# Four-layer graph network: in the attention layer, VectorE splits k directly behind the score maximum

**Profiler page.** The page is one execution under the profiler, slowest core; times in us unless marked ns, Lnnn a source line. Parts: engine busy times, 40 slices in busy tenths (PEclk is TensorE's granted clock), DMA queues, the critical chain, the costliest instruction groups (busy, mean ns, idle before and its releaser), DMA issues. The chain is left out here.

```text
span 3220.6 us, 54279 instructions
## 1 busy us (share of the span) xinstructions
PE 3121.1 (97%) x18528; PEld 1546.2 (48%) x18528; DVE 2652.0 (82%) x5102; ACT 1697.0 (53%) x3155; POOL 1672.0 (52%) x919
## 2 busy tenths in 40 slices
PE   7999999998999999999999999999999999999996
PEld 3444444434555555555555544444444444444442
DVE  5899999997676766766767689999999999999998
ACT  4444444546666666666666445454444444544443
POOL 3566666663333333333333356666666666666665
PEclk9999999999999999999999999999999999999999
DMA  3233333331111101011102232333234333323331
GB/s 134 98 131 131 118 114 121 131 131 43 34 33 66 34 33 34 33 66 33 33 33 73 86 122 109 124 121 129 107 131 149 115 122 122 131 107 128 131 115 69
DMA packets 117813, 304.11 MB, mean 94 GB/s; under 512 B 7008, under 2 KB 91360, under 8 KB 99232
## 3 DMA queue, kind: packets, MB, share of 16 engines
q1 hardware_dynamic: 116064, 299.43, 25.2%
q10 hardware_dynamic: 1600, 2.80, 0.2%
HBM read 250.70 MB, written 51.51 MB: 94 GB/s over the span
## 5 line engine op out<-in xcount | busy, mean ns | idle before, releaser
L1231 DVE SCALAR_TENSOR_TENSOR wts<-vb,ucol,bank 128x512 f32<-128x512 f32 x2304 | 1528.6, 739 | 103.2 <-PE bank L596 92.3
L563 PE MATMUL bank<-wcat,hnT 128*128 128x384 f32 x2304 | 797.0, 492 | 2.3 <-ACT hnT L869 1.7
L593 PE MATMUL bank<-wts,negm 128*32 128x512 f32 x4608 | 674.5, 597 | 14.2 <-DVE wts L1231 14.0
L596 PE MATMUL bank<-wts,negm 128*3 128x512 f32 x4608 | 669.8, 594 | 0.0
L1592 POOL TENSOR_SCALAR hn<-zb,rinv 128x512 f32<-128x512 f32 x384 | 265.6, 693 | 671.8 <-DVE rinv L1376 365.8
L563 PEld LDWEIGHTS bank<-wcat,hnT 128*128 128x128 f32 x2304 | 418.9, 190 | 365.3 <-issue 80.4
L1502 POOL TENSOR_TENSOR o<-o,rcp 128x1536 f32<-128x1536 f32 x46 | 127.9, 2780 | 485.5 <-ACT o L909 485.5
L1384 DVE COPY wts<-bank 128x512 f32<-128x512 f32 x384 | 260.2, 678 | 141.7 <-PE bank L757 140.5
L1082 ACT ACTIVATE zb<-accT,nmax 128x512 f32<-128x512 f32 x384 | 276.1, 719 | 142.8 <-DVE nmax L1368 140.0
L873 ACT ACTIVATE hb<-bank 128x384 f32<-128x384 f32 x192 | 94.2, 490 | 428.9 <-PE bank L563 428.9
L1368 DVE CUSTOM_DVE_ANT_0 accT<-bank,negm 128x512 f32<-128x512 f32 x384 | 263.5, 686 | 58.4 <-PE bank L748 55.0
(11 more groups left out here) (101 smaller groups left out, 4192.8 us busy)
## 6 DMA issues: line engine op xcount, KB each, us to landing
vb<-vd SPq DMA_DIRECT2D x144, 1024.0 KB, 6.3
out<-res SPq DMA_DIRECT2D x64, 768.0 KB, 3.6
xin<-out SPq DMA_DIRECT2D x48, 768.0 KB, 4.8
maskb<-adj_t SPq DMA_DIRECT2D x48, 512.0 KB, 7.2
res<-out SPq DMA_DIRECT2D x16, 768.0 KB, 4.7
xin<-x SPq DMA_DIRECT2D x14, 768.0 KB, 4.6
maskb<-adj SPq DMA_DIRECT2D x16, 256.0 KB, 7.0
vd<-vrow SPq DMA_DIRECT2D x144, 8.0 KB
```

What stands on the lines that cost most here:

```text
L563: last = nc.tensor.matmul(bank[:, 0:D], hnT[:, c, n * P:(n + 1) * P], wcat[:, c, cols], start=c == 0, stop=c == KC - 1)
L593: nc.tensor.matmul(acc[32 * q:32 * q + 32, :], vals[:, s, t, Q * g + q, :], wts[:, v % 2, tt, q, :], start=t == 0, stop=t == NT - 1, tile_ ...
L596: last = nc.tensor.matmul(den[32 * q:32 * q + GROUPS, :], dden[:, s, t, Q * g + q, 2 - g:5 - g], wts[:, v % 2, tt, q, :], start=g == 0 and ...
L1231: last = nc.vector.scalar_tensor_tensor(out=wts[:, v % 2, tt, q, :], in0=vb[:, Q * g + q, :], scalar=ucol[:, s, t, Q * g + q:Q * g + q + 1 ...
```

**Timings so far.**

| | before |
|---|---|
| median of 3 runs | 3226.8 us (3225.07 to 3227.69) |
| the profiled execution: its time, its span | 3222.38 us, 3220.6 us |
| busy: TensorE matmul / VectorE / ScalarE / GpSimd | 97% / 82% / 53% / 52% |
| granted TensorE clock, mean | 0.997 of full speed |

**Computes.**

```python
h = jnp.maximum(_layernorm(x, axis=-1), 0.0)
q = _heads(h @ Wq + bq); k = _heads(h @ Wk + bk); v = _heads(h @ Wv + bv)
scores = jnp.einsum('bhqd,bhkd->bhqk', q, k) / np.sqrt(HEAD_SIZE)
probs = jax.nn.softmax(scores + bias, axis=-1)      # bias: 0 on an edge, else NEG
ctx = jnp.einsum('bhqk,bhkd->bhqd', probs, v)
x = x + ctx.reshape(...) @ Wf + bf
```

**Change tried.** The splits of q and k move out of the shared loop into a helper. Those of q stay where they were, behind the copy of turned probabilities and the residual; those of k are issued directly behind the maximum of the unit. The units themselves, the semaphores and the other engines' programs are the same. The splits of the first graph (`split(i, M_FIRST + u - 2)`) stay where they were.

```diff
+                def splits_of(i, u, prev, nxt, back, kind):
+
+                    n = TASK_AT.get(u - back)
+                    if nxt and n in SPLIT and MTASKS[n][0] == kind:
+                        split(i + 1, n)
+                    n = LATE_AT.get(u - back)
+                    if prev and n in SPLIT and MTASKS[n][0] == kind:
+                        split(i, n)
+
                 def at(i, s, u, prev, nxt):
                     masked(i, s, u)
+
+                    splits_of(i, u, prev, nxt, 2, "k")
                     if u >= 1:
                         invert(i, u - 1)
                     elif prev:
                         invert(i - 1, UNITS - 1)
...
                     if prev and u in OUT_AT:
                         residual(i - 1, OUT_AT[u])
 
-
-                    for back, kind in ((1, "q"), (2, "k")):
-                        if nxt and (TASK_AT.get(u - back) in SPLIT and MTASKS[TASK_AT[u - back]][0] == kind):
-                            split(i + 1, TASK_AT[u - back])
-                        if prev and (LATE_AT.get(u - back) in SPLIT and MTASKS[LATE_AT[u - back]][0] == kind):
-                            split(i, LATE_AT[u - back])
+                    splits_of(i, u, prev, nxt, 1, "q")
```

**Estimate beforehand.** TensorE was taken to set the pace in the middle layer; removing its 1.37 us wait in 15 graphs gives 20.5 us, less 1 us for late hand-overs, so 3207 us, range 3202 to 3216.

**After the run.** Faster: a run takes 0.68% less time than it did.

| | before | after |
|---|---|---|
| median (lowest to highest) | 3225.94 us (3223.12 to 3227.69, 4 runs) | 3203.74 us (3203.45 to 3203.82, 4 runs) |
| the profiled execution: its time, its span | 3222.38 us, 3220.6 us | 3203.76 us, 3202.0 us |

The ratio is 0.9932, with a 95% interval of 0.992 to 0.9944: 22.2 us less by the medians, 18 to 26 us by the interval. The forecast was 3207 us, range 3202 to 3216.

A forecast was written before the change was run, and what follows sets the result against it.

The forecast's parts named there:

- The second v product's wait for the bank is what the change takes away: Middle layer: TensorE's second v product waits for VectorE's low part of the first k, 20.5 us in 15 waits.
- The low part needs only the emptied k, and stood behind something slower: VectorE, first k: the low part can start at 1320.3, not 1321.83, filling 1.85 us idle time before the reciprocal.
- The bank is free when the scores end, so the whole 1.37 us goes; 1 us is taken off for late hand-overs: Scores end at 1322.11 with the bank free: 1.37 us goes in 15 graphs, 20.5 us, less 1 us.
- Reciprocal and copy 0.7 us later, the next maximum 0.7 us sooner, at no cost: VectorE: reciprocal and copy run some 0.7 us later; the next maximum starts earlier, the queue ending 0.7 us earlier.
- The second and the third k bring nothing: Second k: the move fills 1.85 us idle time, no TensorE wait named, nothing counted; third k gains nothing.
- The way to slower, TensorE waiting for copies that fall behind: Copy 1.5 us behind at second and third k, TensorE waits: 45 us less 20, about 3252 us; slower 0.04.
- The size: Middle layer: 15 x 1.37 = 20.5 us gained, less 1 us for late hand-overs; 3207 us predicted.

**Why the prediction was right.**

The main cause is shown: in 15 graphs TensorE waited to write its second v product into the bank that VectorE's low part of the first k (the rest that rounding leaves of it) was still reading. The wait rows show 1.37 us each, 20.5 us in all; after the change no such wait is left. The product starts 1.51 us sooner behind the scores ahead of it, 22.7 us in 15 graphs, and the medians fell by 22.2 us, from 3225.94 to 3203.74.

Point by point:

- **The second v product's wait for the bank is what the change takes away.** Held. It was the longest total among TensorE's waits. Giving that product another bank, with VectorE's order as before, took 3201.47 us against 3227.68: the same gain with no move on VectorE. So the bank made TensorE wait, and not a late maximum or a late exponential.
- **The low part needs only the emptied k, and stood behind something slower.** Held. In the trace before, k was emptied at 1320.29 us and the low part started at 1321.83; VectorE had meanwhile waited 1.85 us at the reciprocal for an exponential. Afterwards the low part starts 0.03 us behind the end of the emptying (1311.02 against 1310.99). The Trainium skill, page "PSUM — Partial Sum Buffer", section "Engine vs sequencer instructions", says that VectorE's queue is strictly first in, first out. This trace agrees: the ready work stood 1.54 us behind the waiting reciprocal and the copy.
- **The bank is free when the scores end, so the whole 1.37 us goes; 1 us is taken off for late hand-overs.** The wait went whole, and the deduction was not needed. The limit was put late, at the modelled end of the scores, 0.71 us behind their start: the product starts before that end. The low part ended at 1312.53 us, the weights of the v product were loaded from 1312.65, and the product started at 1312.68, 0.57 us behind the start of the scores. The first v product, which shows no wait, starts 0.55 us behind its scores. The bank comes free hardly earlier than it is wanted, and each delay of the low part's end counts: with the low part between the reciprocal and the copy, 0.77 us of each wait stayed and the kernel took 3219.49 us.
- **Reciprocal and copy 0.7 us later, the next maximum 0.7 us sooner, at no cost.** Held. Counted from the end of the emptying, the reciprocal started at 0.87 us before and 1.57 us after, and the next maximum at 3.07 us before and 2.38 us after. None of TensorE's waits for the copy or for the scaled probabilities grew (3.5 us and 0.3 us in both).
- **The second and the third k bring nothing.** Held. With these two moved alone the kernel took 3227.63 us against 3227.68 before, though VectorE's waits for the exponential fell from 64.5 to 36.8 us. With the first k moved alone it took 3203.78 us, all of the gain.
- **The way to slower, TensorE waiting for copies that fall behind.** It didn't happen: in the change and with the two later splits moved alone, TensorE's waits for the copy were 3.5 us, as before.
- **The size.** The sum was 15 x 1.37 less 1, 19.5 us, and 3207 us; measured were 22.2 us by the medians and 3203.74 us. The term that was too small is the 1.37 us a graph. Measured from the start of the scores, the second v product came at 2.08 us before and at 0.57 us after: 1.51 us a graph, 22.7 us in all. That is 2.2 us more than the wait rows hold, which count from the modelled end of the scores. The 22.7 us lie within the interval of the ratio, 18 to 26 us. The profiled middle layer shows 21.0 us (1069.8 to 1048.8): after the change 3.4 us of its first graph ran at a granted clock of 0.50, before at 1.00, and that graph's stretch took 1.6 us longer; with the first k moved alone, and no such stretch in the layer, it took 1047.6 us, 22.2 us less than before. Runs of the unchanged kernel spread by 7.7 us (3223.46 to 3231.12), so it is the start times, and not the medians, that tell 22.7 us from 20.5.

The Trainium skill, page "Perfetto Trace Analysis", section "Optimization Strategy", says that the same gap repeated on the engine that should be saturated can mean too little SBUF or PSUM for the next tile. The trace agrees, with 15 gaps of 1.37 us that another bank removed; it adds that releasing the bank sooner did as much.

**What to carry to other kernels.**

Look for a wait of the pacing engine that repeats once a round, and follow its releaser back through its own queue: if it was ready and stood behind an instruction that waits for something else, moving it ahead is worth that wait, times its count, as long as nothing that falls behind is waited for: here the reciprocal and the copy came 0.7 us later, and TensorE's waits for the copy stayed at 3.5 us. Take the size of the wait from start to start, against a like instruction that doesn't wait. Filling idle time on an engine that doesn't set the pace is worth nothing in itself: at the later k's 27.7 us of VectorE's waits for the exponential went away, 15.1 us came back as waits for the emptied k, and the time stayed the same. Count only the moves whose releaser shows up among the pacing engine's waits, and see how far in time the released work is from its next limit.

**What the runs showed that was not expected.**

With the bank free early, TensorE's weights for the v product were loaded from 0.32 us behind the start of the scores (1312.19 against 1311.87, with the other bank); with the bank released only 0.12 us ahead of the load, as after the change, that was 0.54 us (1312.65 against 1312.11). The product itself started 0.54 and 0.57 us behind the scores, so an idle time of 0.26 us in the weight loads' own row cost the matmuls about 0.03 us. Nor does the matmuls' own idle time tell the cost in full: before the change it was 1.37 us, and the product came 1.51 us later than after. What a late release costs is read from start to start of the matmuls.
